# Spreading the preparation of a low-rank weight over the iterations of a projection loop

### What is the reference?

```python
x = L0_attn_x                                  # (4, 4096, 1024) float32
def attn(x):
    r = sigmoid(x @ Wr.T); k = x @ Wk.T; v = x @ Wv.T
    log_decay = log(clip(sigmoid(decay), 1e-7))
    scale = exp(t[:, None] * log_decay[None, :])
    cum = cumsum(k * v / clip(scale, 1e-10), axis=1)
    return _rmsnorm(r * cum * scale, ln_w) @ Wo.T
def ffn(x):
    lilora_weight = up_aux @ (lora_up @ (lora_down @ down_aux))
    return x @ W.T + b + x @ lilora_weight.T
x = x + attn(_layernorm(x))
x = x + ffn(_layernorm(x))
```

### Which lines change?

The block is cut into twelve functions: `lora_down`, `lora_up`, eight pieces of `up_aux`, `m1`, `m2`. They are called two at a time behind each of the prefix iterations of the first half, until none is left, which is after the sixth. The work of a step is the same. One wait of the transposes is on the last reader of `psTb` instead of on all ScalarE work recorded so far.

```diff
+        lsteps = []
+        def _lora_ld():
+            @E("sync", "ld", inc_n=16,
+               waits=[("ve", wstate["cast"].get(id(wstage), 0)),
+                      ("ld", c("ld")), ("w0", c("w0")), ("w1", c("w1"))])
+            def _(e): return e.dma_start(out=wstage[0:4, 0:100], in_=ld_h)
...
+        lsteps.append(_lora_ld)
+        def _lora_lu():
...
+        lsteps.append(_lora_lu)
-        for rc in range(8):
+        def _lora_ua(rc):
             @E("sync", "ld", inc_n=16, waits=[("ve", c("ve")), ("sc", c("sc")),
                                               ("ld", c("ld"))])
             def _(e, rc=rc):
                 return e.dma_start(out=wstage[:, 0:50],
                                    in_=ua_h[rc * 128:(rc + 1) * 128, :])
             @E("vector", "ve", waits=[("ld", c("ld")), ("mm", c("mm"))])
             def _(e): return e.tensor_copy(castbuf[:, 0:50], wstage[:, 0:50])
-            @E("tensor", "mm", waits=[("ve", c("ve")), ("sc", c("sc"))])
+            @E("tensor", "mm", waits=[("ve", c("ve")), ("sc", psTbg["sc"])])
             def _(e): return e.transpose(psTb[0:50, 0:128], castbuf[:, 0:50],
                                          ident_t[:])
             @E("scalar", "sc", waits=[("mm", c("mm"))])
             def _(e, rc=rc):
                 return e.copy(out=uaT[:, rc * 128:(rc + 1) * 128],
                               in_=psTb[0:50, 0:128])
+            psTbg["sc"] = c("sc")
+        for rc in range(8):
+            lsteps.append(lambda rc=rc: _lora_ua(rc))
+        def _lora_m1():
...
+        lsteps.append(_lora_m1)
+        def _lora_m2():
...
+        lsteps.append(_lora_m2)
...
         for m in range(8):
             prefix_iter(0, m, trk, rdy_pre)
+            for _ in range(2):
+                if lsteps:
+                    lsteps.pop(0)()
+        while lsteps:
+            lsteps.pop(0)()
         for m in range(8):
             prefix_iter(1, m, trk, rdy_pre)
```

More of the change, by code:

```diff
@@ L762, in _ @@
[L762 to L775, removed]
-        for rc in range(8):
+        lsteps = []
[4 more added lines that the diff above has]
+            def _(e): return e.dma_start(out=wstage[0:4, 0:100], in_=ld_h)
+            @E("vector", "ve", waits=[("ld", c("ld")),
+                                      ("mm", wstate["tp"].get(id(castbuf), 0))])
+            def _(e): return e.tensor_copy(castbuf[0:4, 0:100], wstage[0:4, 0:100])
+            @E("tensor", "mm", waits=[("ve", c("ve")), ("sc", psTbg["sc"])])
+            def _(e): return e.transpose(psTb[0:100, 0:4], castbuf[0:4, 0:100],
+                                         ident_t[0:4, 0:4])
+            @E("scalar", "sc", waits=[("mm", c("mm"))])
+            def _(e): return e.copy(out=ldT[:], in_=psTb[0:100, 0:4])
+            psTbg["sc"] = c("sc")
@@ new lines, in build_nc, with _ @@
+        lsteps.append(_lora_ld)
+        def _lora_lu():
+            @E("sync", "ld", inc_n=16, waits=[("ve", c("ve")), ("ld", c("ld"))])
+            def _(e): return e.dma_start(out=wstage[0:50, 0:4], in_=lu_h)
+            @E("vector", "ve", waits=[("ld", c("ld")), ("sc", c("sc"))])
+            def _(e): return e.tensor_copy(castbuf[0:50, 0:4], wstage[0:50, 0:4])
+            @E("tensor", "mm", waits=[("ve", c("ve")), ("sc", psTbg["sc"])])
+            def _(e): return e.transpose(psTb[0:4, 0:50], castbuf[0:50, 0:4],
+                                         ident_t[0:50, 0:50])
+            @E("scalar", "sc", waits=[("mm", c("mm"))])
+            def _(e): return e.copy(out=luT[:], in_=psTb[0:4, 0:50])
+            psTbg["sc"] = c("sc")
@@ L791, in _ @@
                               in_=psTb[0:50, 0:128])
[L793 to L812, removed]
@@ L813, in build_nc, with _ @@
-        wstate["cast"][id(wstage)] = max(wstate["cast"].get(id(wstage), 0), c("ve"))
-        wstate["tp"][id(castbuf)] = max(wstate["tp"].get(id(castbuf), 0), c("mm"))
+            psTbg["sc"] = c("sc")
+        for rc in range(8):
+            lsteps.append(lambda rc=rc: _lora_ua(rc))
+        def _lora_m1():
+            @E("sync", "ld", inc_n=16, waits=[("ve", c("ve")), ("ld", c("ld"))])
+            def _(e): return e.dma_start(out=wstage[0:100, :], in_=da_h)
+            @E("vector", "ve", waits=[("ld", c("ld")), ("sc", c("sc")), ("mm", c("mm"))])
+            def _(e): return e.tensor_copy(castbuf[0:100, :], wstage[0:100, :])
+            ve_da = c("ve")
+            for j in range(2):
+                @E("tensor", "mm", waits=([("ve", ve_da), ("sc", c("sc"))] if j == 0 else ()))
+                def _(e, j=j):
+                    return e.matmul(psR[0:4, j * 512:(j + 1) * 512], ldT[:],
+                                    castbuf[0:100, j * 512:(j + 1) * 512],
+                                    start=True, stop=True)
+            @E("scalar", "sc", waits=[("mm", c("mm"))])
+            def _(e): return e.copy(out=m1[:], in_=psR[0:4, 0:1024])
@@ new lines, in build_nc, with _ @@
+        lsteps.append(_lora_m1)
+        def _lora_m2():
+            for j in range(2):
+                @E("tensor", "mm", waits=[("sc", c("sc"))])
+                def _(e, j=j):
+                    return e.matmul(psR[0:50, j * 512:(j + 1) * 512], luT[:],
+                                    m1[:, j * 512:(j + 1) * 512], start=True, stop=True)
+            @E("scalar", "sc", waits=[("mm", c("mm"))])
+            def _(e): return e.copy(out=m2[:], in_=psR[0:50, 0:1024])
+            wstate["cast"][id(wstage)] = max(wstate["cast"].get(id(wstage), 0), c("ve"))
+            wstate["tp"][id(castbuf)] = max(wstate["tp"].get(id(castbuf), 0), c("mm"))
```

### What does the profiler show before the change?

The page is one execution under the profiler, slowest core; times in us unless marked ns, Lnnn a source line. Parts: engine busy times, 40 slices in busy tenths (PEclk is TensorE's granted clock), DMA queues, the critical chain, the costliest instruction groups (busy, mean ns, idle before and its releaser), DMA issues.

```text
span 853.3 us, 8679 instructions; the slowest of 8 cores (847.9 to 853.3 us)
## 1 busy us (share of the span) xinstructions
PE 539.2 (63%) x2558; PEld 249.8 (29%) x2558; DVE 359.4 (42%) x478; ACT 342.6 (40%) x458; POOL 77.7 (9%) x43
## 2 busy tenths in 40 slices
PE   0343420799847581965766526577776754999994
PEld 0332310244323230422222212233333322444441
DVE  2443320143333333344444441444544432667664
ACT  2656550234343434344444442544444412232331
POOL 1000000033312121111111110111111100000000
PEclk9999999999988776899788957788988876999998
DMA  4666510200010101000000000311112003244241
GB/s 120 220 208 219 173 52 9 68 1 1 0 41 34 50 25 50 1 25 25 25 26 25 25 0 1 99 50 50 50 52 70 28 0 98 99 148 142 106 149 74
DMA packets 19520, 56.27 MB, mean 66 GB/s; under 512 B 5934, under 2 KB 5934, under 8 KB 19474
## 3 DMA queue, kind: packets, MB, share of 16 engines
q1 hardware_dynamic: 19474, 55.73, 20.2%
HBM read 47.32 MB, written 8.39 MB: 65 GB/s over the span
## 4 chain that ended last, share of the span: by engine, by line
PE 34%; ACT 23%; DVE 21%; issue 10%; POOL 5%; DMA 4%; SPq 1%; DVEq 1%; ACTq 1%; POOLq 0%
PE psK L361 9%; PE psV L361 7%; PE psTb L263 4%; PE psV L591 4%; ACT lnT L349 3%; PE psK L637 3%; DVE u_m L472 2%; POOL k_m L402 2%; POOL k_m L466 2%; PE psTb L344 2%; ACT slotA L271 2%; ACT csbuf L460 2%; ACT castbuf L699 2%; DVE u_m L382 2%; DMA wstage<-up_aux 2%
## 5 line engine op out<-in xcount | busy, mean ns | idle before, releaser
L361 PE MATMUL psK<-lnT,slotA 128*128 128x512 bf16 x512 | 155.5, 471 | 1.7 <-ACT k_m L436 0.9
L361 PE MATMUL psV<-lnT,slotB 128*128 128x512 bf16 x512 | 115.7, 379 | 3.9 <-DVE u_m L382 3.9
L361 PEld LDWEIGHTS psK<-lnT,slotA 128*128 128x128 bf16 x512 | 59.5, 117 | 89.3 <-issue 55.4
L361 PE MATMUL psR<-lnT,slotC 128*128 128x512 bf16 x256 | 64.2, 409 | 18.6 <-ACT csbuf L485 18.6
L344 PE MATMUL psTb<-ident_t,yA 128*128 128x128 bf16 x192 | 23.9, 303 | 71.4 <-ACT lnT L349 49.3
L361 PEld LDWEIGHTS psV<-lnT,slotB 128*128 128x128 bf16 x512 | 49.6, 98 | 65.8 <-issue 6.9
L263 PE MATMUL psTb<-ident_t,castbuf 128*128 128x128 bf16 x224 | 25.1, 281 | 64.9 <-DVE castbuf L257 38.5
L466 POOL TENSOR_TENSOR k_m<-u_m,csbuf 128x1024 f32<-128x1024 f32 x16 | 37.5, 2343 | 312.6 <-ACT csbuf L460 312.6
L402 POOL TENSOR_TENSOR k_m<-u_m,csbuf 128x1024 f32<-128x1024 f32 x16 | 37.6, 2350 | 289.9 <-ACT csbuf L398 289.9
L591 PE MATMUL psV<-slotB,lnT 128*128 128x512 bf16 x256 | 59.5, 387 | 2.7 <-ACT lnT L579 2.7
L440 DVE TENSOR_TENSOR u_m<-k_m,psV 128x1024 f32<-128x1024 f32 x16 | 19.5, 1221 | 83.4 <-ACT csbuf L450 24.1
(11 more groups left out here) (128 smaller groups left out, 712.0 us busy)
## 6 DMA issues: line engine op xcount, KB each, us to landing
xt<-x_own SPq DMA_DIRECT2D x32, 512.0 KB, 3.8
xt<-x_pre SPq DMA_DIRECT2D x16, 512.0 KB, 6.3
wstage<-Wo SPq DMA_DIRECT2D x8, 512.0 KB, 3.3
xt<-Wf SPq DMA_DIRECT2D x8, 512.0 KB, 3.4
out<-k_m SPq DMA_DIRECT2D x6, 512.0 KB, 2.9
out<-u_m SPq DMA_DIRECT2D x5, 512.0 KB, 2.9
out<-csbuf SPq DMA_DIRECT2D x5, 512.0 KB, 2.9
wstage<-Wk SPq DMA_DIRECT2D x4, 512.0 KB, 5.0
```

Source lines behind the costliest of these rows:

```text
L361: return e.matmul(ps[:, j * 512:(j + 1) * 512], wtile(slot, kc, m), lnT_mt(kc, h * H + j * 512, 512), start=(kc == 0), stop=(kc == 7))
```

### How fast was the old version?

| | before |
|---|---|
| time, median of 3 (range) | 854.31 us (853.22 to 855.43) |
| profiled execution | 854.79 us, span of its slowest core 853.3 us |
| PE busy | 539.2 us (63%) |
| DVE busy | 359.4 us (42%) |
| ACT busy | 342.6 us (40%) |
| POOL busy | 77.7 us (9%) |
| DMA, mean over the span | 66 GB/s |

### What was predicted before the run?

It took one serial chain of loads, casts, transposes and copies to bound every core; K and V, exposed tails and steps summed to 156 us against 96.7, about 59 more, put at 57: 911 us, 8 in 10 between 899 and 918.

### What happened to the run time?

Run time went up by 6.0%.

The kernel with the change took 905.58 us (median of 8 runs, 905.13 to 906.42). The ratio to the kernel before is 1.0597 (95% interval 1.0585 to 1.0609): about 51 us slower. Three slow executions, 882.60 us of the kernel before, 931.59 us of the kernel with the change and 916.69 us of one further down, are left out of the medians; the latter two show a granted clock of 0.75 to 0.77 on one die where the other has 0.84 to 0.86.

A forecast was written before the change was run, and what follows sets the result against it.

The forecast's parts named there:

- strongest rival: First-half prefix loop: loads and casts run ahead of the tail, the 35.6 us block vanishes, about 820 us; faster 0.03.
- The tail, said to be 7.4 us: Behind each of the first six prefix iterations, TensorE sits through multiply to column copy before the next K projection: 7.4 us.
- The steps, said to stay serial: In the breaks, loads, casts, transposes and copies still follow one another: eight up_aux steps 25.0 us, last part 8.9.
- The pairs of `up_aux` steps: Two steps behind an iteration's tail, 3.1 us each, about 5.9 us per break in the second to fifth iterations.
- the last pair: Sixth break, from the down_aux load to the projection: 8.9 us.
- K, said to stay at 6.09 us after breaks: K projection after each break runs slowly, 6.09 against 3.62 us; a fast pace would save 2.5 to 2.7 each time.
- The sum: First-half prefix loop: K and V, tails and steps together 156 us where 96.7 pass today, about 59 us more.
- nothing behind this stage changes: After the first-half prefix loop: nothing changes, so the difference, put at 57 us, should reach the end.

### Why was the prediction right?

The main cause of the 51 us is that TensorE now sits through the tail of six prefix iterations (multiply, clamp, GpSimd product, reduction and column copy), which the next K projection used to cover: 45 us. The prediction said so, and gave 911 us with a range of 899 to 918; the kernel took 905.58. Its strongest rival, that loads and casts run ahead of the tail so that the steps vanish behind the projections (about 820 us), did not come about: in the second iteration the column copy starts at 156.42 us, and the first load of the break at 156.75.

On one core (core 7) in both traces, the stretch from the prologue's last transposes to the first K projection of the second half went from 98.6 us (118.43 to 217.06) to 154.7 (118.53 to 273.26). Rows of the kernel before on that core:

```profile
118.43 1.01 PE L344 MATMUL psTb<-ident_t,yA 128*128 128x128 bf16 x8 [2.10 <-ACT lnT L349]
...
213.61 3.61 PE L361 MATMUL psV<-lnT,slotB 128*128 128x512 bf16 x16 [0.70 <-DVE u_m L382]
217.06 3.62 PE L361 MATMUL psK<-lnT,slotA 128*128 128x512 bf16 x16
```

Of the 56.1 us:

- **The tail, said to be 7.4 us in each of six breaks, is the cause and was sized rightly.** From the end of V to the end of the column copy it took 7.5 to 7.6 us, six times: 45.4 us. With all twelve steps behind the first iteration, so that one tail is exposed (and fewer K projections start slowly), the kernel took 862.10 us. With the steps recorded ahead of the tail, so that the tail of the iteration before passes while TensorE is in its projections, it took 859.49 (a part of that gain is the first load of each break, which then ran under the projections too).
- **The steps, said to stay serial, did.** Between the end of the copy and the next K projection they took 37.1 us in all (82.4 us of breaks less six tails), against 35.9 us for the block before on this core (120.69 to 156.56). The pairs of `up_aux` steps took 5.8 to 5.9 us, as said, and the last pair 11.1 where 8.9 was said. Spreading them hid nothing. With the loads issued ahead the kernel took 881.55 us: 24 us less, still 27 above the kernel before, and the first transpose of each of the first five breaks still waited 8.2 to 8.3 us. The Trainium skill, *DMA: Bandwidth & Descriptors*, section *Rules for kernel authors*, says to issue a transfer early and wait for it late; the run agrees with its 24 us, and shows that it does not mend the order of the engines.
- **K, said to stay at 6.09 us after breaks, was slow, but not always that slow.** The seven slow K projections took 5.07 to 6.50 us against 3.62; together 15.2 us over the fast pace, where the kernel before paid 2.1 once. The sum had put them at about 19 us (seven times 9.85 us for K and V where some 7.1 pass at the fast pace). Three of them (5.07, 5.12, 5.12) were a microsecond quicker than said. With extra matmuls that kept TensorE at work in five breaks, K took 3.63 us and the kernel 897.66, 7.9 less than with the change. So about 13 us of the 56 come from the pace (15.2 less 2.1).
- **Two small terms went the other way and were not in the sum.** The first K starts 0.8 us after the start of the last transposes, where the first step's transpose had started 2.3 us after it, since K does not wait for the last copy into `lnT`: 1.4 us. And the old loop's later iterations took up to 7.8 us where 6.9 pass at full pace, because V waited 0.40 to 0.70 us for VectorE; the loop with breaks never gets so dense: about 3 us.

Sum: 45.4 + 1.2 + 13.1 - 1.4 - 3.1 = 55.2, against 56.1 measured. The rest is how the rows are counted: where one projection follows another directly their rows overlap by 0.17 us (3.62 long, 3.45 apart), and in front of the six breaks they do not, which makes 1.0 us.

The pace shows in these rows of the kernel with the change: busy time and granted clock in the first break and in the K and V projections behind it (stretch, its us, PE, PEld, DVE, ACT, POOL busy with counts, PEclk, DMA share, GB/s).

```profile
128.96:139.17 10.21, 0.34 (x2) 0.23 (x3) 3.65 (x6) 1.22 (x2) 2.34 (x1) 0.62 0.00 0
139.17:145.30 6.13, 6.13 (x17) 2.25 (x17) 0.00 (x0) 0.19 (x1) 0.00 (x0) 0.53 0.00 0
145.50:149.00 3.50, 3.50 (x17) 1.45 (x15) 0.00 (x0) 2.15 (x2) 0.00 (x0) 1.00 0.00 0
```

In the break TensorE was busy for 0.34 of 10.21 us and the granted clock fell; K ran at 0.53 of full speed, nearly all of it at the 1.2 GHz level, and V behind it at 1.00, 2.4 GHz. The Trainium skill, *TensorE: Matmul & The Clock Gate*, section *HAM oscillation — how this bites in real kernels*, describes a loop whose matmuls wait for DMA in every tile and so start at the low clock in every tile. The trace agrees, though TensorE here waits for a tail and a chain of small steps: behind each of the six breaks K took 5.07 to 6.50 us.

**The step that was off most beside the pace** is the last one, that nothing behind this stage changes. The stage grew by 56.1 us on core 7, its span by 52.5 (851.7 to 904.2): 3.6 us came back later. Of that 1.7 us came back at once: from the second half's first K projection to its first transposes it took 21.1 us (273.26 to 294.34) instead of 22.8 (217.06 to 239.9), as its first two V projections do not wait for VectorE, which had held up each of them by 0.70 us before. These two rows are on TensorE, of the kernel with the change (the second V projection without a wait, and the first transposes):

```profile
283.62 3.62 PE L361 MATMUL psV<-lnT,slotB 128*128 128x512 bf16 x16
294.34 1.01 PE L344 MATMUL psTb<-ident_t,yA 128*128 128x128 bf16 x8 [7.10 <-ACT yA L332]
```

Of the rest, 1.1 us came back between the last transposes in the second half and the first of the next stage (338.5 to 368.4 before, 393.0 to 421.8 after) and 1.1 us behind that stage's last transposes. No run shows why, and the span of core 7 alone lay between 847.6 and 853.5 us in other executions of the kernel before, so 2 us may be nothing but spread.

The prediction's sum came to 59 us. It put the change at 57 and named no term for the 2 us that it took off, so that these went the right way was luck. From 59 down to the 52.5 of core 7 (51 in the medians) lead the quicker K projections (about 4 us), the earlier first K (1.4) and these 3.6 us; the slightly longer steps (37.1 us against 35.6 in the sum) go the other way.

### What carries over to other kernels?

Work that is to fill gaps must be recorded where its inputs are ready and where the engine has a gap. Behind an iteration's tail and ahead of the next iteration's matmuls it has neither: here TensorE took its instructions in the recorded order, so two transposes of 0.27 us held up the projection behind them for 13.3 us, until everything ahead of their casts was done. Before spreading a serial block over a loop, look up what the loop overlaps across its iterations: every break pays that overlap again (here 7.5 us), so all twelve steps in one break were 43 us cheaper than two steps in each of six. And count the pace after each break as a cost of its own (here about 13 us for six breaks).

### What was not expected of the hardware?

The granted clock does not show a slow stretch everywhere. In the kernel before, the K projection that starts at 157.05 has 14 matmuls in its first 5.45 us, and V behind it has all 16 in 3.62 us, yet both stretches read 1.00 in the granted clock (same columns as above):

```profile
157.05:162.50 5.45, 5.45 (x14) 1.94 (x14) 0.00 (x0) 1.00 (x1) 0.00 (x0) 1.00 0.00 0
163.30:166.70 3.40, 3.40 (x18) 1.51 (x17) 0.00 (x0) 2.15 (x2) 0.00 (x0) 1.00 0.00 0
```

The first K projection of the kernel with the change took 6.16 us and reads 1.00 as well (119.40 to 125.30), while its second, of 6.47 us, reads 0.53. So the duration of equal matmuls is the safer reading. Why the first slow stretch reads 1.00 stays open. Also, matmuls that nobody needs made the kernel with the change 7.9 us faster when they filled a wait.
